# Splitting the softmax exponentials of a fused transformer kernel: four of twelve heads read from PSUM with a bias

## The chip, the cores and the metric

The kernel runs on one core of a Trainium2 chip. The metric is the device time of one execution in microseconds (us), smaller is better. TensorE multiplies and transposes, VectorE and ScalarE work element by element, GpSimd (POOL) does a few elementwise steps, and SyncE issues transfers. Matrix products land in PSUM, eight banks of 512 fp32 values per partition.

## What is computed

The reference chains three blocks on 16 samples, each of which has 64 image tokens and 32 text tokens, 96 in all, and a width of 192:

```
h = tok(x)                       # patches, FFN, window attention (12 heads, 64 tokens), FFN
h = concat(h, txt)               # 96 tokens
h = h + attn(layernorm(h))       # gated convolution, attention b (12 heads of 16), FFN
h = h + ffn(layernorm(h))        # attention c (12 heads of 64, gated), projection
```

In the attentions b and c, with 96 queries and 96 keys in each head:

```
scores = q @ k.T * scale
attn   = softmax(scores, axis=-1)     # exp(scale*(s - max)) / sum
out    = attn @ v
```

Everything is fp32. Softmax of c is multiplied by a gate per head.

## The kernel before

The 16 samples go in four groups of four. A group passes chain a (the token block and the convolution), b (attention and FFN) and c (gated attention). Chains d and e are twins of a and c on other buffers, for the first group's a and for group 2's c, so that groups overlap. The four samples of a group give units b_s.0 to b_s.3 (scores), b_e (exponentials), b_n (weights), b_pt (transposes of the weights) and b_o (outputs), and the same with c_ or e_ in front. With four groups in b and in c that makes 32 such units. `b_s.2:1` is sample 2 of group 1.

The order of the work is written out by hand in one list, `STEPS_TEXT`. Each engine walks the whole list and executes, strictly in order, its own part of each unit. Each product has PSUM banks, chosen from the same list; `=5` in it sets the first bank. A score unit takes three banks, four heads in each. Before TensorE writes a unit, it waits for the readers of all units that were in these banks last; `READ_BY` names for every unit the semaphore counts that show it was read.

A softmax unit of the kernel before:

- TensorE writes the scores of twelve heads (b: L1042, c: L1162).
- VectorE, `less_max`: maximum of each row and head (L1668, 96x1152), then the difference of scores and maximum, from PSUM to the tensor `pr` in SBUF (L1670, 96x1152). The second count of `b_sub` frees the banks.
- ScalarE, `numerators`: one Exp over `pr` in place, 96x1152, with the scale (L1343). In some places a table load for Exp stands ahead of it, as Gelu and Silu use others.
- VectorE, `weights`: sum (L1679), reciprocal (L1681), in c the gate (L1686), product (L1691).
- TensorE transposes the weights (L1052), ScalarE copies them to SBUF (L1349), TensorE multiplies with v (b: L1071, c: L1181).

Three stretches of the list matter below. In groups 0 and 1 of c:

```
c_s.0:0 a_f2.1:2 b_u.2:1 c_s.1:0 c_n.0:0 c_e.0:0 c_e.1:0 b_f1.0:1 c_n.1:0 b_f1.1:1=2
```

Here c_s.0 has banks 3 to 5 and c_s.1 has banks 2 to 4; ScalarE has in this order the copy of b_u.2 (L1291), then c_e.0. In the late chain:

```
e_s.2:2 e_o.0:2=2 e_v.2:2 e_pt.1:2=2 e_e.2:2 e_s.3:2=5 e_n.2:2 e_o.1:2=0 e_e.3:2 e_v.3:2 e_pr.0:2
```

Here e_s.2 and e_s.3 have the same banks, 5 to 7, and ScalarE has the copy of e_pt.1 (L1349) ahead of e_e.2. In the last group of c, c_s.2 and c_s.3 have the same banks, 3 to 5, with the copy of c_pt.1 ahead of c_e.2. In the other units the next product over the banks comes later in the list than the unit's own Exp, or ScalarE has little to do ahead of that Exp.

Of the kernel before, what the change touches and what calls it, by code (L numbers as in the profile page):

```python
# [28 lines left out]
N = NI + NT  # L29
# [12 lines left out]
ROOT_STEPS, POWER_STEPS = 10, 2  # L42
DVE_HEADS = 16


# [62 lines left out]
def units(text):  # L108
# [30 lines left out]
    "b_v": lambda k: [("b_vB", 1)],  # L139
    "b_s": lambda k: [("b_sub", 2 * k + 2)], "b_pt": lambda k: [("b_pT", k + 1)], "b_o": lambda k: [("b_oT", k + 1)],  # L140
    "b_pr": lambda k: [("x2_tm", k + 1)], "b_f1": lambda k: [("b_h", k + 1)],
    "b_f2": lambda k: [("h2_tm", k + 1)], "c_g": lambda k: [("g_step", 4)], "c_qk": lambda k: [("qk_raw", k + 1)],
    "c_qt": lambda k: [("c_qkT", k + 1)], "c_v": lambda k: [("c_v", k + 1)], "c_s": lambda k: [("c_sub", 2 * k + 2)],
    "c_pt": lambda k: [("c_pT", k + 1)], "c_o": lambda k: [("c_oT", k + 1)],
# [44 lines left out]
def narrow_first_units():  # L189
# [29 lines left out]
    "b_qT": 2, "b_kB": 4, "b_mid": 4, "proj_b": 1, "tproj_b": 1, "bias_cols": 1,  # L219
    "b_vB": 1, "b_sub": 8, "b_exp": 4, "b_pT": 4, "b_w": 12, "b_oT": 4, "x2_tm": 3,  # L220
    "hx": 2, "b_h": 2, "h2_tm": 3,
# [4 lines left out]
    "qkn": 3,  # L226
    "c_qkT": 3, "c_v": 4, "c_mid": 4, "c_sub": 8, "c_exp": 4, "c_pT": 4, "c_w": 16, "c_oT": 4, "out_tm": 3, "out_dma": 16,
}
# [38 lines left out]
def program(nc, xT, txtT, patchT, ident, peT, mask, prio, vec96, vec128, patch_b, tok_ff1, tok_ff2, tok_qkv, tok_proj,  # L267
            in_proj, out_proj, qkv, attn_proj, ffn1, ffn2, ffn2_b, cqkv, cproj, cproj_b, cgate, out):
    ctx = ExitStack()
    with ctx:  # L270
        def sb(name, shape):
            return ctx.enter_context(nc.sbuf_tensor(name, shape, F32))
# [111 lines left out]
        rec = sb("rec", [N, 2, NH])  # L384
        gr = sb("gr", [N, 2, NH])
        side_q = sb("side_q", [128, NH // 2 * TB])
        c_qT, = cut(side_q, (NH // 2, TB))
# [823 lines left out]
        def _(act):  # L1211
# [129 lines left out]
            def numerators(w, stage, s, head):  # L1341
                act.wait_ge(w.S[stage + "_sub"], w.upto(stage + "_sub", w.count(stage), 2 * s + 2))
                act.activation(w.y.pr[:, s % 2, :], w.y.pr[:, s % 2, :], ACT.Exp, scale=head ** -0.5)\  # L1343
                   .then_inc(w.S[stage + "_exp"], 1)

# [81 lines left out]
        def _(dve):  # L1427
# [235 lines left out]

            def less_max(w, stage, s):
                dve.wait_ge(fill_sem(w, (stage + "_s", s)), fill_count(w, (stage + "_s", s)))
                t = slot(w, (stage + "_s", s))[0:N, :, 0:4 * N].rearrange("p b (h k) -> p b h k", k=N)
                mx = smax[:, s % 2, :].rearrange("p (b h) -> p b h", b=3)
                dve.tensor_reduce(mx, t, AX.X, ALU.max).then_inc(w.S[stage + "_sub"], 1)  # L1668
                dve.wait_ge(w.S[stage + "_sub"], w.upto(stage + "_sub", w.count(stage), 2 * s + 1))
                dve.tensor_tensor(w.y.pr[:, s % 2, :].rearrange("p (b h k) -> p b h k", b=3, k=N), t,  # L1670
                                  mx.unsqueeze(3).to_broadcast([N, 3, 4, N]), ALU.subtract)\
                   .then_inc(w.S[stage + "_sub"], 1)

            def weights(w, stage, s):
                done, steps = stage + "_w", PER_GROUP[stage + "_w"] // GS

                e = w.y.pr[:, s % 2, :].rearrange("p (h k) -> p h k", k=N)
                dve.wait_ge(w.S[stage + "_exp"], w.upto(stage + "_exp", w.count(stage), s + 1))
                dve.tensor_reduce(psum[:, s % 2, :], e, AX.X, ALU.add).then_inc(w.S[done], 1)  # L1679
                dve.wait_ge(w.S[done], w.upto(done, w.count(stage), steps * s + 1))  # L1680
                dve.reciprocal(rec[:, s % 2, :], psum[:, s % 2, :]).then_inc(w.S[done], 1)  # L1681
                dve.wait_ge(w.S[done], w.upto(done, w.count(stage), steps * s + 2))
                factor = rec
                if stage == "c":
                    dve.wait_ge(w.S["gates"], w.upto("gates", w.count(stage)))
                    dve.tensor_tensor(gr[:, s % 2, :], rec[:, s % 2, :],  # L1686
                                      w.y.gates[:, s].rearrange("p o n -> p (o n)"), ALU.mult)\
                       .then_inc(w.S[done], 1)
# [164 lines left out]
            def a_tb(w, _):  # L1853
# [6 lines left out]
                           "a_pr": a_pr, "a_ht": a_ht, "a_u": a_u, "b_u": b_u, "c_u": c_u, "a_in": a_in, "a_cv": a_cv,  # L1860
                           "a_gt": a_gt, "a_out": a_out, "b_s": lambda w, s: less_max(w, "b", s), "b_n": lambda w, s: weights(w, "b", s),
                           "b_pr": b_pr, "b_f2": b_f2,
                           "c_g": c_g, "c_qk": c_qk, "c_s": lambda w, s: less_max(w, "c", s), 
                           "c_n": lambda w, s: weights(w, "c", s),
# [157 lines left out]
```

## Time and profile before

| | |
|---|---|
| median of 3 runs | 605.81 us (603.74 to 607.81) |
| the profiled run | 603.76 us |
| its span in the trace | 601.9 us |
| TensorE matmul busy | 542.8 us, 90% |
| TensorE weight loads | 410.2 us, 68% |
| VectorE busy | 428.6 us, 71% |
| ScalarE busy | 293.3 us, 49% |
| GpSimd busy | 93.7 us, 16% |
| mean granted TensorE clock | 0.957 of full |

How to read it: busy shares are averages over the span. The chain that ended last is found backwards from the last instruction, at each step to what released it. A group of instructions gives count, total busy time, mean duration of one, and how long its engine stood idle just ahead of it, with what ended the idleness. PEclk is the granted clock of TensorE, of 2.4 GHz.

### The profile page before, as it was taken

The page shows a single profiled execution, that of the slowest core. Times are in us where ns is not written, and L with a number is a line of the kernel's source. Part 1 is how long each engine was busy: PE and PEld are TensorE (multiplying, and loading weights), DVE is VectorE, ACT ScalarE, POOL GpSimd, SP SyncE. Part 2 cuts the span into 40 slices and gives each one's busy share as a digit, 9 for nine tenths or more (in the row PEclk, how much of TensorE's full clock was granted, in tenths as well). Part 3 has the DMA queues.
Part 4 walks back from the last instruction along what each step waited for, and adds up shares of the span by engine and source line. Part 5 has one row for each costly group of instructions (what it writes and reads, how often), then busy time and mean ns, then how long its engine had stood idle before and what let it go on. Part 6 is the DMA issues. An engine that isn't in the chain of part 4 may idle for free.

```text
span 601.9 us, 10570 instructions
## 1 busy us (share of the span) xinstructions
PE 542.8 (90%) x4337; PEld 410.2 (68%) x4337; DVE 428.6 (71%) x878; ACT 293.3 (49%) x392; POOL 93.7 (16%) x84
## 2 busy tenths in 40 slices
PE   5899989878988899999999899999959899989796
PEld 4666667566876666787876666786846667785575
DVE  3145787698668848877868848877739889849882
ACT  0234444635346456747346556747344557524552
POOL 6033200000210304210010304210000131012100
PEclk9799999958999999999998999999987999999798
DMA  9993010000000000100000000000000000000000
GB/s 212 293 213 100 1 60 1 7 1 2 1 1 1 2 1 9 47 7 2 2 20 1 1 1 2 1 2 1 2 20 2 1 0 2 1 22 0 2 1 21
DMA packets 12673, 15.99 MB, mean 27 GB/s; under 512 B 6235, under 2 KB 10048, under 8 KB 12240
## 3 DMA queue, kind: packets, MB, share of 16 engines
q1 hardware_dynamic: 9712, 12.71, 8.3%
q10 hardware_dynamic: 2400, 2.00, 1.1%
q0 software_dynamic: 512, 0.59, 0.6%
q8 instruction: 35, 0.57, 0.4%
q14 instruction: 14, 0.11, 0.1%
HBM read 14.11 MB, written 1.18 MB: 25 GB/s over the span
## 4 chain that ended last, share of the span: by engine, by line
PE 62%; DVE 23%; ACT 6%; issue 4%; POOL 2%; DMA 1%; ACTq 0%; DVEq 0%; POOLq 0%
PE ps L681 12%; PE ps L994 9%; PE ps L671 6%; PE ps L691 6%; PE ps L1052 5%; PE ps L814 4%; DVE smax L1668 3%; DVE pr L1670 3%; PE ps L772 3%; PE ps L1162 2%; DVE psum L1679 2%; PE ps L1042 2%; PE ps L1138 2%; PE ps L874 2%; DVE ss L1778 2%
## 5 line engine op out<-in xcount | busy, mean ns | idle before, releaser
L1668 DVE TENSOR_REDUCE smax<-ps 96x12 f32<-96x1152 f32 x32 | 43.2, 1349 | 29.0 <-PE ps L1042 17.3
L1343 ACT ACTIVATE pr<-pr 96x1152 f32<-96x1152 f32 x28 | 32.6, 1163 | 46.0 <-DVE pr L1670 46.0
L1052 PE MATMUL ps<-w_ident,pr 96*96 96x96 f32 x336 | 36.0, 261 | 7.1 <-DVE pr L1691 4.2
L1349 ACT ACTIVATE pT<-ps 96x1152 f32<-96x1152 f32 x28 | 31.5, 1126 | 18.8 <-PE ps L1052 18.8
L1052 PEld LDWEIGHTS ps<-w_ident,pr 96*96 96x96 f32 x336 | 30.8, 134 | 14.4 <-DVE pr L1691 7.4
L1679 DVE TENSOR_REDUCE psum<-pr 96x12 f32<-96x1152 f32 x28 | 37.5, 1341 | 1.9 <-ACT pr L1343 1.9
L1670 DVE TENSOR_TENSOR pr<-ps,smax 96x1152 f32<-96x1152 f32 x28 | 37.9, 1353 | 1.0
L1376 ACT ACTIVATE squares<-ps 128x1536 f32<-128x1536 f32 x12 | 17.4, 1451 | 29.3 <-PE ps L691 22.9
L671 PE MATMUL ps<-w_cqkv,side_c 128*96 128x384 f32 (+1 forms) x96 | 29.2, 530 | 1.7 <-DVE pr L1670 1.7
L1933 POOL TENSOR_TENSOR squares<-squares,qk_root 128x512 f32<-128x512 f32 x8 | 16.6, 2080 | 84.7 <-DVE qk_root L1469 84.7
L1042 PE MATMUL ps<-b_kB,heads 32*96 32x192 f32 x192 | 21.5, 393 | 8.0 <-ACT b_kB L1326 3.8
L1778 DVE TENSOR_REDUCE ss<-squares 128x24 f32<-128x1536 f32 x12 | 21.0, 1747 | 10.3 <-ACT squares L1376 10.3
L1907 POOL TENSOR_TENSOR side_wide<-attn,w_mask 128x1024 f32<-128x1024 f32 (+1 forms) x12 | 18.5, 1562 | 62.8 <-ACT attn L1240 56.2
L994 PE MATMUL ps<-w_ff,b_kB 128*128 128x192 f32 x144 | 25.1, 330 | 0.0
L681 PE MATMUL ps<-w_cqkv,side_c 128*128 128x512 f32 (+1 forms) x72 | 25.0, 492 | 0.0
L1042 PEld LDWEIGHTS ps<-b_kB,heads 32*96 32x96 f32 x192 | 15.2, 179 | 13.5 <-issue 6.9
L994 PEld LDWEIGHTS ps<-w_ff,b_kB 128*128 128x128 f32 x144 | 23.3, 190 | 1.0 <-issue 0.8
L1881 POOL TENSOR_TENSOR x_root<-x_root,minus_half 128x6 f32<-128x6 f32 (+1 forms) x6 | 6.5, 1091 | 108.7 <-DVE x_root L1568 68.9
L1691 DVE TENSOR_TENSOR pr<-pr,rec 96x1152 f32<-96x1152 f32 x16 | 21.7, 1354 | 0.6
L1232 ACT ACT_TABLE_LOAD x7 | 9.0, 1283 | 26.1 <-PE ps L691 26.0
L994 PE MATMUL ps<-w_cproj,b_kB 128*128 128x192 f32 x108 | 20.7, 344 | 0.7 <-ACT b_kB L1408 0.7
L1881 POOL TENSOR_TENSOR ln_root<-ln_root,minus_half 128x3 f32<-128x3 f32 x8 | 6.8, 853 | 86.8 <-DVE ln_root L1568 86.8
(353 smaller groups left out, 1311.8 us busy)
## 6 DMA issues: line engine op xcount, KB each, us to landing
x_in<-in_xT SPq DMA_DIRECT2D x3, 768.0 KB, 4.5
b_kB<-in_cqkv SPq DMA_DIRECT2D x1, 1152.0 KB
w_cqkv<-in_cqkv SPq DMA_DIRECT2D x1, 864.0 KB
out<-side_c ACTq DMA_DIRECT2D x3, 288.0 KB, 2.3
w_cqkv<-in_cqkv SPq DMA_DIRECT2D x1, 855.0 KB
heads<-in_xT ACTq DMA_DIRECT2D x3, 256.0 KB, 4.3
side_in<-in_patchT SPq DMA_DIRECT2D x3, 192.0 KB, 3.8
side_tok<-in_tok_ff SPq DMA_DIRECT2D x2, 288.0 KB, 6.8
```

The lines of the kernel that those rows point to most:

```text
L671: m = pe.matmul(out_ap, lhs(n, kc, r), rhs(n, kc, r), start=opens and banks[n] not in banks[:n], stop=closes and banks[n] not in banks[n + ...
L681: m = pe.matmul(out_ap, lhs, rhs, start=opens and bank not in [x[0] for x in wide[:n]], stop=closes and bank not in [x[0] for x in wide[n ...
L691: m = pe.matmul(out_ap, lhs(half, r), rhs(half, r), start=opens and part == 0, stop=closes and part == 1)
L994: m = pe.matmul(t[:, 0:D], lhs[:, kc, tile * 128:(tile + 1) * 128], rhs[:, kc, :], start=(kc == 0), stop=(kc == n_k - 1))
L1042: m = pe.matmul(t[0:N, bank, second * 2 * N:(second + 1) * 2 * N], b_qT[r, c, s * N:(s + 1) * N], b_kBv[r, :, c, s * N:(s + 1) * N], start ...
L1052: m = pe.transpose(t[0:N, h // 4, (h % 4) * N:(h % 4 + 1) * N], w.y.pr[:, s % 2, h * N:(h + 1) * N], w_ident[0:N, 0:N])
L1343: act.activation(w.y.pr[:, s % 2, :], w.y.pr[:, s % 2, :], ACT.Exp, scale=head ** -0.5)\
L1349: act.activation(w.y.pT[:, :, :].rearrange("p (b h) t -> p b (h t)", b=3), t[0:N, :, 0:4 * N], ACT.Copy)\
L1668: dve.tensor_reduce(mx, t, AX.X, ALU.max).then_inc(w.S[stage + "_sub"], 1)
L1670: dve.tensor_tensor(w.y.pr[:, s % 2, :].rearrange("p (b h k) -> p b h k", b=3, k=N), t, mx.unsqueeze(3).to_broadcast([N, 3, 4, N]), ALU.su ...
L1679: dve.tensor_reduce(psum[:, s % 2, :], e, AX.X, ALU.add).then_inc(w.S[done], 1)
L1778: dve.tensor_reduce(ss[:, :], sq.rearrange("p (h d) -> p h d", d=HD2), AX.X, ALU.add)\
```

## The change

The exponentials of heads 8 to 11 no longer pass through VectorE's difference. VectorE multiplies their maxima by minus the scale (a tensor_scalar of 96x4 into the new tensor `less`), and the difference covers heads 0 to 7. ScalarE reads heads 8 to 11 from the third PSUM bank of the scores, one activation of 96x96 each, with `less` as bias and the scale, and then takes the Exp of heads 0 to 7 in `pr`. ScalarE's first four wait only for the negation. The banks are free when both VectorE's difference and ScalarE's four have been done, so `READ_BY` of the scores has two entries. The sums wait for both parts of the exponentials. The counts per group are raised to match; the list of the order and the banks are the same.

```diff
+DVE_LESS = 8
-    "b_s": lambda k: [("b_sub", 2 * k + 2)], ...
+    "b_s": lambda k: [("b_sub", 3 * k + 3), ("b_exp", 2 * k + 1)], ...
-    "c_s": lambda k: [("c_sub", 2 * k + 2)],
+    "c_s": lambda k: [("c_sub", 3 * k + 3), ("c_exp", 2 * k + 1)],
-    "b_sub": 8, "b_exp": 4,          # the same for c
+    "b_sub": 12, "b_exp": 8,
+        less = sb("less", [N, 2, NH - DVE_LESS])
...
             def numerators(w, stage, s, head):
-                act.wait_ge(w.S[stage + "_sub"], w.upto(stage + "_sub", w.count(stage), 2 * s + 2))
-                act.activation(w.y.pr[:, s % 2, :], w.y.pr[:, s % 2, :], ACT.Exp, scale=head ** -0.5)\
-                   .then_inc(w.S[stage + "_exp"], 1)
+                act.wait_ge(w.S[stage + "_sub"], w.upto(stage + "_sub", w.count(stage), 3 * s + 2))
+                t = slot(w, (stage + "_s", s))
+                for h in range(DVE_LESS, NH):
+                    m = act.activation(w.y.pr[:, s % 2, h * N:(h + 1) * N], t[0:N, h // 4, h % 4 * N:(h % 4 + 1) * N], ACT.Exp,
+                                       scale=head ** -0.5, bias=less[:, s % 2, h - DVE_LESS:h - DVE_LESS + 1])
+                m.then_inc(w.S[stage + "_exp"], 1)
+                act.wait_ge(w.S[stage + "_sub"], w.upto(stage + "_sub", w.count(stage), 3 * s + 3))
+                part = w.y.pr[:, s % 2, 0:DVE_LESS * N]
+                act.activation(part, part, ACT.Exp, scale=head ** -0.5).then_inc(w.S[stage + "_exp"], 1)
...
                 dve.tensor_reduce(mx, t, AX.X, ALU.max).then_inc(w.S[stage + "_sub"], 1)
-                dve.wait_ge(w.S[stage + "_sub"], w.upto(stage + "_sub", w.count(stage), 2 * s + 1))
-                dve.tensor_tensor(w.y.pr[:, s % 2, :].rearrange("p (b h k) -> p b h k", b=3, k=N), t,
-                                  mx.unsqueeze(3).to_broadcast([N, 3, 4, N]), ALU.subtract)\
-                   .then_inc(w.S[stage + "_sub"], 1)
+                dve.wait_ge(w.S[stage + "_sub"], w.upto(stage + "_sub", w.count(stage), 3 * s + 1))
+                dve.tensor_scalar(less[:, s % 2, :], smax[:, s % 2, DVE_LESS:NH], -head ** -0.5, None, ALU.mult)\
+                   .then_inc(w.S[stage + "_sub"], 1)
+                b = DVE_LESS // 4
+                dve.tensor_tensor(w.y.pr[:, s % 2, 0:DVE_LESS * N].rearrange("p (b h k) -> p b h k", b=b, k=N), t[:, 0:b],
+                                  mx[:, 0:b].unsqueeze(3).to_broadcast([N, b, 4, N]), ALU.subtract)\
+                   .then_inc(w.S[stage + "_sub"], 1)
...
-                dve.wait_ge(w.S[stage + "_exp"], w.upto(stage + "_exp", w.count(stage), s + 1))
+                dve.wait_ge(w.S[stage + "_exp"], w.upto(stage + "_exp", w.count(stage), 2 * s + 2))
```

## Rows read from the trace of the kernel before

**Rows 1.** The page: busy time by engine, then the chain's shares by engine.

```profile
PE 542.8 (90%) x4337; PEld 410.2 (68%) x4337; DVE 428.6 (71%) x878; ACT 293.3 (49%) x392; POOL 93.7 (16%) x84
...
PE 62%; DVE 23%; ACT 6%; issue 4%; POOL 2%; DMA 1%; ACTq 0%; DVEq 0%; POOLq 0%
```

**Rows 2.** Groups by form: busy us, mean ns of one, idle us before, releaser.

```profile
L1670 DVE TENSOR_TENSOR pr<-ps,smax 96x1152 f32<-96x1152 f32 x28 | 37.9, 1353 | 1.0
...
L1343 ACT ACTIVATE pr<-pr 96x1152 f32<-96x1152 f32 x28 | 32.6, 1163 | 46.0 <-DVE pr L1670 46.0
...
L1232 ACT ACTIVATE side_wide<-ps,v_bias 128x256 f32<-128x256 f32 x36 | 13.8, 482 | 5.7 <-PE ps L681 4.7 <-PE ps L691 1.0
...
L1362 ACT ACTIVATE b_kB<-ps,v_bias 128x384 f32<-128x384 f32 x24 | 12.0, 584 | 4.5 <-PE ps L681 2.3 <-PE ps L691 2.2
...
L1539 DVE TENSOR_TENSOR attn<-ps,a_max 128x768 f32<-128x768 f32 x6 | 5.7, 958 | 0.2
...
L1258 ACT ACTIVATE attn<-attn 128x768 f32<-128x768 f32 x6 | 5.0, 840 | 10.5 <-DVE attn L1539 10.5
...
L1367 ACT ACTIVATE gsm<-gsm 96x56 f32<-96x56 f32 x4 | 1.0, 249 | 4.8 <-DVE gsm L1728 4.8
```

**Rows 3.** Timeline, two small steps on VectorE: start us, us, engine line, operation.

```profile
106.39 0.17 DVE L1568 TENSOR_SCALAR x_root<-x_mv 128x3 f32<-128x3 f32 x1
106.46 0.16 DVE L1571 TENSOR_SCALAR x_root<-x_mv 128x3 f32<-128x3 f32 x1
```

**Rows 4.** Chain in order of time: first and last of its 14 differences.

```profile
114.88 1.35 DVE pr L1670
...
583.52 1.37 DVE pr L1670
```

**Rows 5.** Timeline 245 to 252, group 0: around the second scores of c.

```profile
245.00 2.30 ACT L1232 ACTIVATE side_wide<-ps,v_bias 128x256 f32<-128x256 f32 x6 [1.10 <-PE ps L681]
...
247.59 1.35 DVE L1670 TENSOR_TENSOR pr<-ps,smax 96x1152 f32<-96x1152 f32 x1
...
249.53 1.26 PE L1162 MATMUL ps<-side_k,side_q 64*96 64x96 f32 x24
249.64 0.67 ACT L1291 ACTIVATE bT<-ps,v_split 128x384 f32<-128x384 f32 x1 [2.33 <-PE ps L734]
...
250.33 1.28 ACT L1343 ACT_TABLE_LOAD   x1
...
251.62 1.16 ACT L1343 ACTIVATE pr<-pr 96x1152 f32<-96x1152 f32 x1
```

**Rows 6.** Stretches: length, busy PE, PEld, DVE, ACT, POOL; granted clock; DMA.

```profile
119.00:123.00 4.00, 1.84 (x21) 1.55 (x18) 3.93 (x4) 2.21 (x4) 0.00 (x0) 0.93 0.02 4
123.00:140.00 17.00, 15.04 (x110) 11.37 (x108) 15.81 (x21) 7.57 (x10) 0.00 (x0) 0.52 0.00 0
247.00:257.00 10.00, 10.00 (x80) 7.77 (x78) 9.09 (x11) 6.78 (x8) 0.00 (x0) 1.00 0.01 2
```

**Rows 7.** Timeline 384 to 386, group 1: the same place.

```profile
384.34 1.26 PE L1162 MATMUL ps<-side_k,side_q 64*96 64x96 f32 x24
...
385.14 1.28 ACT L1343 ACT_TABLE_LOAD   x1
```

**Rows 8.** Timeline 516 to 520: around e_s.3.

```profile
518.57 1.26 PE L1162 MATMUL ps<-side_wide,attn 64*96 64x96 f32 x24
518.67 1.13 ACT L1349 ACTIVATE side_tff<-ps 96x1152 f32<-96x1152 f32 x1 [0.31 <-PE ps L1052]
519.70 1.15 ACT L1343 ACTIVATE side_tok<-side_tok 96x1152 f32<-96x1152 f32 x1
```

**Rows 9.** Timeline near the end: a sum that waited for ScalarE's Exp.

```profile
579.02 1.35 DVE L1679 TENSOR_REDUCE psum<-pr 96x12 f32<-96x1152 f32 x1 [1.66 <-ACT pr L1343]
```

**Rows 10.** Timeline: the same eight matmuls at either level of the clock.

```profile
275.58 2.28 PE L671 MATMUL ps<-w_cqkv,side_c 64*96 64x384 f32 x8
...
565.98 4.00 PE L671 MATMUL ps<-w_cqkv,side_c 64*96 64x384 f32 x8 [1.72 <-DVE pr L1670]
```

More of the change, by code:

```diff
@@ L139 @@
     "b_v": lambda k: [("b_vB", 1)],
-    "b_s": lambda k: [("b_sub", 2 * k + 2)], "b_pt": lambda k: [("b_pT", k + 1)], "b_o": lambda k: [("b_oT", k + 1)],
+    "b_s": lambda k: [("b_sub", 3 * k + 3), ("b_exp", 2 * k + 1)], "b_pt": lambda k: [("b_pT", k + 1)], "b_o": lambda k: [("b_oT", k + 1)],
     "b_pr": lambda k: [("x2_tm", k + 1)], "b_f1": lambda k: [("b_h", k + 1)],
     "b_f2": lambda k: [("h2_tm", k + 1)], "c_g": lambda k: [("g_step", 4)], "c_qk": lambda k: [("qk_raw", k + 1)],
-    "c_qt": lambda k: [("c_qkT", k + 1)], "c_v": lambda k: [("c_v", k + 1)], "c_s": lambda k: [("c_sub", 2 * k + 2)],
+    "c_qt": lambda k: [("c_qkT", k + 1)], "c_v": lambda k: [("c_v", k + 1)], "c_s": lambda k: [("c_sub", 3 * k + 3), ("c_exp", 2 * k + 1)],
     "c_pt": lambda k: [("c_pT", k + 1)], "c_o": lambda k: [("c_oT", k + 1)],
@@ L219 @@
     "b_qT": 2, "b_kB": 4, "b_mid": 4, "proj_b": 1, "tproj_b": 1, "bias_cols": 1,
-    "b_vB": 1, "b_sub": 8, "b_exp": 4, "b_pT": 4, "b_w": 12, "b_oT": 4, "x2_tm": 3,
+    "b_vB": 1, "b_sub": 12, "b_exp": 8, "b_pT": 4, "b_w": 12, "b_oT": 4, "x2_tm": 3,
     "hx": 2, "b_h": 2, "h2_tm": 3,
@@ L226 @@
     "qkn": 3,
-    "c_qkT": 3, "c_v": 4, "c_mid": 4, "c_sub": 8, "c_exp": 4, "c_pT": 4, "c_w": 16, "c_oT": 4, "out_tm": 3, "out_dma": 16,
+    "c_qkT": 3, "c_v": 4, "c_mid": 4, "c_sub": 12, "c_exp": 8, "c_pT": 4, "c_w": 16, "c_oT": 4, "out_tm": 3, "out_dma": 16,
 }
@@ L1662, in sum_and_norm, with less_max @@
                     normalise(w, "ln_u", u2, x, w.x.mv["ln_mv"], w.x.root["ln_root"][:, 1, 0:TILES_B])
-            def less_max(w, stage, s):
+            def less_max(w, stage, s, head):
                 dve.wait_ge(fill_sem(w, (stage + "_s", s)), fill_count(w, (stage + "_s", s)))
@@ L1860, in _ @@
                            "a_pr": a_pr, "a_ht": a_ht, "a_u": a_u, "b_u": b_u, "c_u": c_u, "a_in": a_in, "a_cv": a_cv,
-                           "a_gt": a_gt, "a_out": a_out, "b_s": lambda w, s: less_max(w, "b", s), "b_n": lambda w, s: weights(w, "b", s),
+                           "a_gt": a_gt, "a_out": a_out, "b_s": lambda w, s: less_max(w, "b", s, HD), "b_n": lambda w, s: weights(w, "b", s),
                            "b_pr": b_pr, "b_f2": b_f2,
-                           "c_g": c_g, "c_qk": c_qk, "c_s": lambda w, s: less_max(w, "c", s),
+                           "c_g": c_g, "c_qk": c_qk, "c_s": lambda w, s: less_max(w, "c", s, HD2),
                            "c_n": lambda w, s: weights(w, "c", s),
```

## The prediction

> **What bounds the kernel now.** I read the busy shares first. TensorE is busy for 90% of the span, VectorE for 71%, ScalarE for 49% [rows 1]. The chain that ended last goes 62% through TensorE, 23% through VectorE and 6% through ScalarE [rows 1]. So TensorE sets the time wherever its queue is fed, and each hole in its queue is paid at once. VectorE sets it only inside the softmax bursts. ScalarE has room in total, so what counts there is when its instructions come, not how many there are.
>
> Next, the groups of instructions with their shapes. A softmax unit has a maximum and then a difference (1353 ns) on VectorE, and one Exp of 96x1152 (1163 ns) on ScalarE. There are 32 units; the rows show 28 of each, and the four units of the late chain use other tensors. Ahead of the 28 Exps ScalarE idled 46.0 us, all of it for the difference, or 1.6 us each [rows 2]. An Exp that starts before the difference can fill exactly that hole.
>
> Last, I went through the order list and the PSUM places for every score unit, asking which unit of TensorE comes next over its banks, and where ScalarE's turn for this Exp stands relative to it. Before, VectorE alone gave the banks back. After, ScalarE must too, and it is strictly in order. In most units ScalarE is idle then. In three it is not.
>
> **Cost on VectorE.** The difference shrinks to 96x768. The nearest row, the same operation from PSUM on 128x768, takes 958 ns [rows 2], so 0.39 us goes. Added is the tensor_scalar that negates and scales four maxima. A tensor_scalar of three elements takes 0.17 us, but the next one starts 0.07 us after it when it needn't wait [rows 3], and the new difference doesn't wait for it. Net: 0.39 - 0.07 = 0.32 us less per unit, 10.2 us less over 32 units. The bound on the other side is a negation that overlaps nothing: 0.39 - 0.17 = 0.22.
>
> How much reaches the end is read from the chain: 14 differences lie in it, the first at 114.88, the last at 583.52 [rows 4]. Ten are followed by VectorE's own next instruction: 10 x 0.32 = -3.2 us. Three release TensorE, one the Exp.
>
> **Cost on ScalarE.** Four Exps of 96x96 from PSUM with a bias pointer are in no row. Gelu from PSUM with a bias pointer takes 482 ns at 256 elements and 584 ns at 384 [rows 2], so 0.8 ns per element, and 96 would take 354 ns. Six of the former run in 2.30 us [rows 5], not 6 x 0.48 = 2.89, so neighbours overlap by 0.12. Four then take 3 x 0.23 + 0.35 = 1.05 us. The lower bound is Exp of 96x56 without a pointer, 249 ns [rows 2], overlapped alike: 0.65 us. The upper is four 482s with no overlap: 1.93 us. I take 1.05, because the shape, source and pointer are those of the Gelu rows. The remaining 96x768 Exp takes 840 ns by the 128x768 row [rows 2]. ScalarE's busy time rises by 1.05 + 0.84 - 1.16 = 0.7 us per unit, or 23 us in all, mostly in the 46 us of idle time.
>
> The Trainium skill ("ScalarE: Activation LUTs", What ACT_TABLE_LOAD costs) speaks against small activations: about 280 ns fixed with a pointer bias plus 0.833 ns per element, back-to-back ones overlapping by 93 ns. By that four would take an estimated 1.16 us, and three stalls below would grow by 0.11 us each.
>
> Where ScalarE is idle, counted from the end of the maximum: before, the banks are free after 1.35 us and the Exp is done at 1.35 + 1.16 = 2.51. After, the negation ends at 0.17, the four Exps at 0.17 + 1.05 = 1.22, the difference of eight heads meanwhile at 0.07 + 0.96 = 1.03, and the large Exp at 1.22 + 0.84 = 2.06. The banks come back 0.1 us sooner (three times in the chain: -0.3), and the Exp ends 0.45 us sooner, which covers nothing where VectorE is the later one. Nothing queued on ScalarE behind it is delayed there. If ScalarE is busy instead, the 0.7 us are paid.
>
> **Three places where ScalarE comes late.** In group 0 the second scores of stage c lie over two banks of the first, and TensorE writes them at 249.53; the first ones' difference started at 247.59 and so had freed them at 248.94. ScalarE's turn for c_e.0 comes only after b_u.2: it copies at 249.64, loads the Exp table from 250.33 to 251.61, and only then starts the Exp [rows 5]. After, four Exps end at 251.62 + 1.05 = 252.67, and TensorE can start c_s.1 about 3.15 us later than now. Behind it in TensorE's queue wait b_f1 and all that follows; VectorE waits for the new scores too. Nothing covers it, since TensorE is busy for all 10.00 us from 247 to 257 [rows 6]. Group 1 repeats this with scores at 384.34 and a table load at 385.14 [rows 7]. Sum: +6.3 us (bounds 0.65 and 1.93: +5.5 to +8.1).
>
> In the late chain (e), e_s.3 takes the very banks of e_s.2. TensorE writes it at 518.57, but e_e.2 stands behind ScalarE's copy of e_pt.1, which runs from 518.67; Exp starts at 519.70 [rows 8]. After, the banks are free at 520.75: +2.2 us (1.8 to 3.1). Behind it in TensorE's queue stand e_o.1, e_v.3 and e_pr.0.
>
> In the last group's c_s.2, ScalarE's Exp is late by its pT copy as well, and the sum on VectorE waited 1.66 us for it [rows 9]. Split, it ends 1.05 + 0.84 - 0.1 - 1.16 = 0.6 us later, of which c_s.3's sooner Exp returns 0.4: +0.2.
>
> Sum: -3.2 - 0.3 + 6.3 + 2.2 + 0.2 = **+5.2 us**.
>
> **The clock on top.** TensorE was busy 1.84 us of 119 to 123, and then ran from 123 to 140 at a granted clock of 0.52, about 1.2 GHz [rows 6]. The same eight matmuls take 2.28 us at the high level and 4.00 us after a hole near 565 [rows 10]: 1.7 us per such piece. Two new holes of 3.15 us stand in work that is now dense, so each probably costs one piece: +3.4. Against that, the hole of about 2.2 us near 120 shrinks by two differences (0.64 us) and may no longer drop the clock; I set -1.4 for it. Net +2.0.
>
> The span was 601.9 us, its run 603.76, so 1.86 us lie outside; the median of the runs shown is 605.81, 2.05 above that run. I add the change to the median: 605.8 + 5.2 + 2.0 = **613.0 us**.
>
> **Rivals.**
>
> A, the forecast: three waits for banks behind ScalarE outweigh VectorE's gain. 611 without any clock loss (0.25), 613 to 615 with one or two pieces lost (0.47). For it: the rows above and an order that is fixed. Against it: nothing but the sizes.
>
> B, it is dearer: the activations take the upper bound, so the three stalls come to 11.2, and the clock falls after all three and lasts longer, as from 123 to 140. 605.8 - 3.5 + 0.2 + 11.2 + 3 x 1.7 = 618.8, say up to 621. Chance 0.10. For it: a half-clock stretch of 17 us exists. With my central stalls and the clock lost after all three, and nothing given back near 120, the sum is 605.8 + 5.2 + 5.1 = 616.1; that case is inside A's range. The Trainium skill ("TensorE: Matmul & The Clock Gate", Part 1) has the throttled clock as the default state, which activity releases, and so leans to this dearer case.
>
> C, the holes are swallowed: TensorE's later waits for VectorE shrink by what it stood still. Then 605.8 - 3.5 + 0.2 = 602.5. Chance 0.13. It decides once less than 3.3 us of the 8.5 reach the end. Against it: the chain behind both places goes on through TensorE, and VectorE itself waits for the late scores.
>
> D, the other side: VectorE is the real bound, so all 32 units save 0.32 us, and the bank waits are hidden. 605.8 - 10.2 = 595.6, faster. It needs VectorE to be the pacer outside the bursts, where the chain has it at 23% only; it decides if more than half of the 32 differences bind and the stalls stay under 4 us. Chance 0.05.
>
> **Numbers.** About 1% (6 us) is what a measurement of this kernel can tell from no change. Slower by over 1% is above 611.9: most of the 0.47, a third of the 0.25, all of B: 0.60. Faster by over 1% is D and a little of C: 0.06. Same: 0.34. The range from 604.0 to 620.0 leaves out D, most of C and the end of B. A's own range is 609 to 617.
>
> **What would show it.** (1) The difference near 0.96 us, 32 negations of about 0.17. (2) 128 small Exps of about 0.35 us, overlapping. (3) TensorE idle for about 3 us ahead of c_s.1 of groups 0 and 1 (line with 64x96 weights, some 250 and 385 us in), and 2 us ahead of e_s.3, released by ScalarE's Exp. (4) A low granted clock right behind the first two. (5) VectorE's busy time down by some 10 us, ScalarE's up by 23. I am wrong if TensorE doesn't idle at those three places, if later holes close by as much, or if small Exps take under 0.2 us each.

## The result, and the profile after

| | before | after |
|---|---|---|
| median, us (18 runs of each, taken beside each other) | 607.48 | 614.72 |
| lowest and highest, us | 602.75, 612.94 | 609.81, 620.51 |
| ratio after to before, 95% interval | | 1.0116 (1.0087 to 1.0145) |
| profiled run: span, us | 601.9 | 611.0 |

The kernel became 1.2% slower, about 7.1 us on the median of before. The forecast was 613.0 us, or +7.2 on the median of before that it started from (605.81). The other 1.7 us to 614.72 is the median of before itself, which came out at 607.48 beside this result. The change in the profiled spans, 9.1 us, is larger, but single runs of one kernel lie some 10 us apart, as the table shows. So positions are read from the profiles and sizes from the ratios. Medians take all runs, here and below; ratios leave out the runs of a kernel that lie over 1.5% above its fastest.

The page of the changed kernel, busy time by engine and then the chain's shares. It answers to [rows 1].

```profile
PE 541.4 (89%) x4337; PEld 407.0 (67%) x4337; DVE 419.0 (69%) x910; ACT 312.3 (51%) x520; POOL 94.5 (15%) x84
...
PE 62%; DVE 15%; ACT 8%; SPq 5%; issue 3%; DMA 3%; POOL 2%; ACTq 0%; DVEq 0%; POOLq 0%
```

VectorE has 9.6 us less work and ScalarE 19.0 us more. TensorE has the same 4337 matmuls and is busy 1.4 us less, yet the span is longer: outside its busy time it now spends 69.6 us, where before spent 59.1 (span less busy time). So the time went into standing still, not into work. VectorE's share of the chain fell from 23% to 15%, which is far more than 9.6 us of a span of 611: the path now runs through other work.

The groups of instructions by form, of the changed kernel (busy us, mean ns, idle us before and its releaser). They answer to the first two of [rows 2].

```profile
L1348 ACT ACTIVATE pr<-ps,less 96x96 f32<-96x96 f32 x112 | 28.6, 333 | 27.9 <-DVE less L1679 27.9
L1682 DVE TENSOR_TENSOR pr<-ps,smax 96x768 f32<-96x768 f32 x28 | 26.5, 946 | 0.0
...
L1353 ACT ACTIVATE pr<-pr 96x768 f32<-96x768 f32 x28 | 23.7, 845 | 0.0
...
L1679 DVE TENSOR_SCALAR less<-smax 96x4 f32<-96x4 f32 x32 | 5.9, 183 | 1.1
```

The difference takes 946 ns (958 was taken), a small Exp 333 ns (354), the large Exp 845 ns (840). The idle time ahead of ScalarE's Exps fell from 46.0 us to 27.9. The small Exps start in what had been a hole, as intended.

The timeline of group 0 of the changed kernel, from the difference of the first scores to TensorE's second ones. It answers to [rows 5].

```profile
248.72 0.17 DVE L1679 TENSOR_SCALAR less<-smax 96x4 f32<-96x4 f32 x1
248.79 0.95 DVE L1682 TENSOR_TENSOR pr<-ps,smax 96x768 f32<-96x768 f32 x1
...
250.76 0.67 ACT L1293 ACTIVATE bT<-ps,v_split 128x384 f32<-128x384 f32 x1 [2.33 <-PE ps L736]
...
251.45 1.28 ACT L1348 ACT_TABLE_LOAD   x1
252.75 1.02 ACT L1348 ACTIVATE pr<-ps,less 96x96 f32<-96x96 f32 x4
253.66 0.84 ACT L1353 ACTIVATE pr<-pr 96x768 f32<-96x768 f32 x1
253.91 2.22 PE L1164 MATMUL ps<-side_k,side_q 64*96 64x96 f32 x24 [3.19 <-ACT pr L1348]
```

VectorE is done with the eight heads at 249.74. The bank of heads 8 to 11 is ScalarE's to free. ScalarE idles 2.33 us for TensorE's b_u, copies bT, loads a table, and only then takes the four heads. TensorE waits 3.19 us for the last of them. VectorE waits for the same scores: its next maximum can only follow the matmuls.

Group 1 does the same, and e_s.3 in the late chain likewise, there behind ScalarE's copy of e_pt.1. The timeline of the changed kernel at these places answers to [rows 7, 8].

```profile
389.48 1.28 ACT L1348 ACT_TABLE_LOAD   x1
390.78 1.02 ACT L1348 ACTIVATE pr<-ps,less 96x96 f32<-96x96 f32 x4
...
391.94 1.26 PE L1164 MATMUL ps<-side_k,side_q 64*96 64x96 f32 x24 [3.19 <-ACT pr L1348]
...
526.26 1.13 ACT L1358 ACTIVATE side_tff<-ps 96x1152 f32<-96x1152 f32 x1 [0.31 <-PE ps L1054]
527.29 1.01 ACT L1348 ACTIVATE side_tok<-ps,less 96x96 f32<-96x96 f32 x4
...
528.45 1.26 PE L1164 MATMUL ps<-side_wide,attn 64*96 64x96 f32 x24 [2.22 <-ACT side_tok L1348]
```

The three waits are 3.19, 3.19 and 2.22 us, 8.6 us together.

The table by stretch of the changed kernel: the hole and what follows it in group 0, then in group 1, then the stretches that answer to [rows 6] (length, busy PE, PEld, DVE, ACT, POOL, granted clock, DMA share, GB/s).

```profile
251.00:254.00 3.00, 0.09 (x2) 0.12 (x3) 0.44 (x1) 2.97 (x7) 0.00 (x0) 0.99 0.00 0
254.00:257.50 3.50, 3.50 (x36) 3.50 (x36) 1.33 (x1) 0.50 (x1) 0.00 (x0) 0.52 0.00 0
389.00:392.00 3.00, 0.06 (x2) 0.09 (x3) 0.47 (x1) 2.97 (x7) 0.00 (x0) 1.00 0.00 0
392.00:395.50 3.50, 3.50 (x40) 2.78 (x41) 2.22 (x3) 1.20 (x4) 0.00 (x0) 1.00 0.00 0
...
119.00:124.00 5.00, 3.55 (x21) 2.52 (x20) 4.86 (x7) 2.34 (x6) 0.00 (x0) 0.81 0.00 0
124.00:140.00 16.00, 12.82 (x115) 9.58 (x114) 14.49 (x21) 8.90 (x18) 0.00 (x0) 0.72 0.01 2
```

Both holes look alike: TensorE does under 0.1 us of work in 3 us and ScalarE is busy throughout. Behind the first the granted clock is 0.52, about 1.2 GHz, behind the second 1.00, 2.4 GHz. Near 120 the clock still falls, now in pieces (0.72 on average over 124 to 140, against 0.52 before).

A running comparison of the same TensorE matmul in both traces shows where the span grew. Both kernels have the same 4337 matmuls in the same order, so each row is one matmul: its start in before, its start in the changed kernel, and the difference.

| place | before | after | offset |
|---|---|---|---|
| last matmul ahead of c_s.1, group 0 | 249.33 | 250.45 | +1.1 |
| c_s.1, group 0 | 249.53 | 253.91 | +4.4 |
| FFN near 256 | 255.58 | 261.56 | +6.0 |
| last matmul ahead of c_s.1, group 1 | 384.14 | 388.48 | +4.3 |
| c_s.1, group 1 | 384.34 | 391.94 | +7.6 |
| last matmul ahead of e_s.3 | 518.39 | 525.98 | +7.6 |
| e_s.3 | 518.57 | 528.45 | +9.9 |
| near 547 | 546.81 | 557.99 | +11.2 |
| near 570 | 569.81 | 577.75 | +7.9 |
| last outputs of c | 595.00 | 604.07 | +9.1 |

At one matmul in each of the three places the offset jumps, by 3.3, 3.3 and 2.3 us: 8.8 us of the 9.1 by which the span grew. No other wait of TensorE changed by more than 1.2 us, and none of the three jumps is given back by a shorter wait right behind it. Among the other movements the largest are pieces at half clock in one profile or the other: +1.6 right behind c_s.1 of group 0 and +1.6 near 543, where the changed kernel's profile ran slow, and -1.7 near 320 and -1.6 at 566 [rows 10], where before's did.

### The profile page after: what moved, and what is told of

The parts are those of the page before. It is cut to its first block, busy times and chain, and to the rows that moved or that the text cites. A ratio compares the mean times of both kernels' runs of the same rounds, so it can differ in the third digit from the quotient of the medians.

```text
span 611.0 us, 10745 instructions
## 1 busy us (share of the span) xinstructions
PE 541.4 (89%) x4337; PEld 407.0 (67%) x4337; DVE 419.0 (69%) x910; ACT 312.3 (51%) x520; POOL 94.5 (15%) x84
## 4 chain that ended last, share of the span: by engine, by line
PE 62%; DVE 15%; ACT 8%; SPq 5%; issue 3%; DMA 3%; POOL 2%; ACTq 0%; DVEq 0%; POOLq 0%
PE ps L683 14%; PE ps L996 10%; PE ps L693 7%; PE ps L673 6%; PE ps L1054 5%; SPq L560 3%; DMA w_cproj<-in_cproj 3%; DVE smax L1677 3%; PE ps L1164 3%; PE ps L816 3%; PE ps L1183 2%; PE ps L1140 2%; PE ps L876 2%; PE ps L1044 2%; DVE pr L1703 2%
## 5 line engine op out<-in xcount | busy, mean ns | idle before, releaser
L1348 ACT ACTIVATE pr<-ps,less 96x96 f32<-96x96 f32 x112 | 28.6, 333 | 27.9 <-DVE less L1679 27.9
L673 PE MATMUL ps<-w_cqkv,side_c 128*96 128x384 f32 (+1 forms) x96 | 27.6, 505 | 0.9 <-ACT pr L1348 0.9
L1044 PE MATMUL ps<-b_kB,heads 32*96 32x192 f32 x192 | 20.0, 361 | 8.6 <-ACT b_kB L1328 3.8
L1682 DVE TENSOR_TENSOR pr<-ps,smax 96x768 f32<-96x768 f32 x28 | 26.5, 946 | 0.0
L683 PE MATMUL ps<-w_cqkv,side_c 128*128 128x512 f32 (+1 forms) x72 | 26.3, 512 | 0.0
L1353 ACT ACTIVATE pr<-pr 96x768 f32<-96x768 f32 x28 | 23.7, 845 | 0.0
L1044 PEld LDWEIGHTS ps<-b_kB,heads 32*96 32x96 f32 x192 | 13.7, 161 | 14.0 <-issue 7.2
L1164 PE MATMUL ps<-side_k,side_q 64*96 64x96 f32 x288 | 16.1, 261 | 7.2 <-ACT pr L1348 6.4
L683 PE MATMUL ps<-xlT,side_in 128*128 128x384 f32 (+1 forms) x64 | 21.0, 480 | 1.3 <-ACT pr L1348 1.3
```

The lines of the kernel that those rows point to most:

```text
L673: m = pe.matmul(out_ap, lhs(n, kc, r), rhs(n, kc, r), start=opens and banks[n] not in banks[:n], stop=closes and banks[n] not in banks[n + ...
L683: m = pe.matmul(out_ap, lhs, rhs, start=opens and bank not in [x[0] for x in wide[:n]], stop=closes and bank not in [x[0] for x in wide[n ...
L1044: m = pe.matmul(t[0:N, bank, second * 2 * N:(second + 1) * 2 * N], b_qT[r, c, s * N:(s + 1) * N], b_kBv[r, :, c, s * N:(s + 1) * N], start ...
L1164: m = pe.matmul(t[0:N, at // 4, (at % 4) * N:(at % 4 + 1) * N], w.y.c_qT[r, n, s * N:(s + 1) * N], w.y.c_kT[r, n, s * N:(s + 1) * N], star ...
L1348: m = act.activation(w.y.pr[:, s % 2, h * N:(h + 1) * N], t[0:N, h // 4, h % 4 * N:(h % 4 + 1) * N], ACT.Exp, scale=head ** -0.5, bias=les ...
```

## The experiments

All ratios are to the kernel before, timed beside each one on the same chip. Its medians there were 607.81, 608.38 and 608.16 us. The theory is that of the forecast: three TensorE waits for banks that ScalarE frees late cost more than VectorE's saving. The main rivals were that VectorE paces the kernel, that the holes are swallowed, and that 128 small activations are dear in themselves.

| run | what it is | median us | ratio (95%) |
|---|---|---|---|
| e1_three_whole | changed, but three units as before | 605.46 | 0.9955 (0.9913 to 0.9998) |
| e2_held | before, with the three waits only | 618.94 | 1.0189 (1.0138 to 1.0241) |
| e3_eight_only | before, difference of eight heads | 603.75 | 0.9952 (0.9921 to 0.9982) |
| e4_order | changed, c_e.0 ahead of b_u.2 | 608.00 | 1.0000 (0.9962 to 1.0038) |
| e5_order_late | e4 and e_e.2 ahead of e_pt.1 | 600.89 | 0.9885 (0.9833 to 0.9937) |
| e6_whole_tail | e1 and c_e.2 ahead of c_pt.1, last group | 603.02 | 0.9899 (0.9865 to 0.9932) |
| e7_eight_heads | changed, eight heads on ScalarE | 633.51 | 1.0392 (1.0325 to 1.0459) |
| e8_before_tail | before, e6's move of order alone | 608.62 | 0.9984 (0.9948 to 1.0021) |
| e9_order_tail | e5 and e6's move of order | 603.84 | 0.9952 (0.9918 to 0.9987) |
| e10_before_order | before, e5's order | 607.47 | 1.0022 (0.9993 to 1.0051) |
| e11_order_again | e5, unedited | 603.69 | 0.9950 (0.9909 to 0.9990) |
| e12_after_again | changed kernel, unedited | 618.38 | 1.0142 (1.0077 to 1.0207) |

**Take the change away at three of 32 places (e1).** In c_s.0 of groups 0 and 1 and in e_s.2 VectorE takes the difference of all twelve heads again (its part of the edit is left out below), one Exp follows, and TensorE doesn't wait for that Exp. The other 29 units stay split.

```diff
+WHOLE = (('c_s', 0, 0), ('c_s', 0, 1), ('e_s', 2, 2))
...
+                    if (name, k, group) in WHOLE and "exp" in read:
+                        continue
...
             def numerators(w, stage, s, head):
+                if w.unit((stage + "_s", s)) in WHOLE:
+                    act.wait_ge(w.S[stage + "_sub"], w.upto(stage + "_sub", w.count(stage), 3 * s + 3))
+                    act.activation(w.y.pr[:, s % 2, :], w.y.pr[:, s % 2, :], ACT.Exp, scale=head ** -0.5)\
+                       .then_inc(w.S[stage + "_exp"], 2)
+                    return
...
```

> The changed kernel, with three of its 32 units as before: c_s.0 of groups 0 and 1 and e_s.2 of the late chain (VectorE takes the difference of twelve heads, ScalarE one Exp of 96x1152, and the banks are free after the difference). Theory 1, the cost is three late bank releases: TensorE's holes of 3.2, 3.2 and 2.2 us vanish with the clock loss behind the first, and what is left is VectorE's saving, so about 3 us faster than the kernel before, ratio 0.995. Rival 1, ScalarE's 0.7 us more per unit is the cost wherever it falls: 29 of 32 units still pay, so about 29/32 of the loss, ratio 1.010. Rival 2, VectorE's saving never reaches the end: ratio 1.000.

The timeline of e1 at the place in group 0: the full difference, and then c_s.1 with no wait for a bank in its row.

```profile
252.58 1.35 DVE L1688 TENSOR_TENSOR pr<-ps,smax 96x1152 f32<-96x1152 f32 x1
...
254.45 0.75 PE L1167 MATMUL ps<-side_k,side_q 64*96 64x96 f32 x12
```

Three units out of 32 turn +1.2% into -0.45%. That is also the price of the other 29: split, they save 2.7 us (0.1 to 5.3). The activations aren't dear in themselves.

**Add only the three waits to before (e2).** TensorE waits at the three places for before's own whole Exp, although it doesn't need to. No softmax instruction changes.

```diff
+HELD = (('c_s', 0, 0), ('c_s', 0, 1), ('e_s', 2, 2))
...
-                for read, n in READ_BY[name](k):
+                held = [(name[0] + "_exp", k + 1)] if (name, k, group) in HELD and name[0] == "c" else \
+                    [("late_c_exp", k + 1)] if (name, k, group) in HELD else []
+                for read, n in READ_BY[name](k) + held:
```

> The kernel before, with one thing added: before TensorE writes over c_s.0 (groups 0 and 1) and e_s.2, it waits for their Exp too, the single one of 96x1152. No small Exp, no negation, VectorE as before. Theory 1: Exp ends at 252.78 where c_s.1 started at 249.53, so holes of about 3.25, 3.25 and 2.3 us, 8.8 us in all, and 1.7 us where the clock falls behind one: 9 to 12 us slower than before, ratio 1.015 to 1.020. Rival, the waits are absorbed by later ones and the loss comes from the small Exps: ratio 1.000 to 1.004.

The timeline of e2 at the three places:

```profile
263.14 1.26 PE L1165 MATMUL ps<-side_k,side_q 64*96 64x96 f32 x24 [3.33 <-ACT pr L1346]
...
402.56 2.24 PE L1165 MATMUL ps<-side_k,side_q 64*96 64x96 f32 x24 [3.33 <-ACT pr L1346]
...
543.51 1.26 PE L1165 MATMUL ps<-side_wide,attn 64*96 64x96 f32 x24 [2.36 <-ACT side_tok L1346]
```

Each hole is 0.14 us longer than in the changed kernel, which is the one Exp of 1.16 us [rows 2] against four of 1.02. They sum to 9.0 us, and the kernel is 11.5 us slower (8.4 to 14.6). A wait that costs nothing is excluded, and so is one that later work swallows. What lies above 9.0, 2.5 us (-0.6 to +5.6), may be the clock's part; the interval doesn't tell it from nothing. With e1 the change is accounted for: +11.5 - 2.7 = +8.8, where the change itself measured +7.1 and, in e12, +8.6.

**VectorE's saving alone (e3).** The difference covers eight heads. The maximum isn't taken off heads 8 to 11, and the one Exp goes over whatever the tile holds there (it is cleared once at the start, VectorE's one instruction more). There is no negation and no small Exp. The result is therefore no softmax; the run gives a price alone.

```diff
+            dve.memset(pr[:, :, :], 0.0)
...
-                dve.tensor_tensor(w.y.pr[:, s % 2, :].rearrange("p (b h k) -> p b h k", b=3, k=N), t,
-                                  mx.unsqueeze(3).to_broadcast([N, 3, 4, N]), ALU.subtract)\
+                dve.tensor_tensor(w.y.pr[:, s % 2, 0:8 * N].rearrange("p (b h k) -> p b h k", b=2, k=N), t[:, 0:2],
+                                  mx[:, 0:2].unsqueeze(3).to_broadcast([N, 2, 4, N]), ALU.subtract)\
```

> The kernel before, with VectorE's difference on eight heads and nothing in its place: heads 8 to 11 get no maximum taken off (ScalarE's single Exp of 96x1152 takes what lies in the buffer, cleared once at the start). It prices the shorter difference alone, 0.40 us less in each of 32 units, with the same bank releases. Theory 1: only the ten differences followed by VectorE's own next step, and three that release TensorE, reach the end: 13 x 0.4 = 5 us faster, ratio 0.991 to 0.994. Rival, VectorE bounds the kernel: 32 x 0.4 = 12.8 us faster, ratio 0.979. Rival, nothing reaches the end: 1.000.

The page of e3, busy time by engine:

```profile
PE 541.2 (90%) x4337; PEld 407.8 (68%) x4337; DVE 418.1 (70%) x879; ACT 293.2 (49%) x392; POOL 95.5 (16%) x84
```

VectorE lost 10.5 us of work, and the end moved by 2.9 us (1.1 to 4.8). This is the fall of rival D: if VectorE set the time, the end would have moved by all of it. It also sizes the prize: taking this much off VectorE is worth some 3 us, at most 4.8, and the change set three holes of 8.6 us against it.

**Move ScalarE's turn (e4, e5).** If the waits come from where the Exp stands in the order, moving it repairs them with the split left whole. e4 puts c_e.0 ahead of b_u.2 in groups 0 and 1 (group 0's line stands for both); e5 puts e_e.2 ahead of e_pt.1 as well.

```diff
-c_s.0:0 a_f2.1:2 b_u.2:1 c_s.1:0 c_n.0:0 c_e.0:0 c_e.1:0
+c_s.0:0 a_f2.1:2 c_e.0:0 b_u.2:1 c_s.1:0 c_n.0:0 c_e.1:0
...
-e_v.2:2 e_pt.1:2=2 e_e.2:2 e_s.3:2=5
+e_v.2:2 e_e.2:2 e_pt.1:2=2 e_s.3:2=5
```

> The changed kernel with one move in the order list, in groups 0 and 1: c_e.0 stands ahead of b_u.2, so that ScalarE takes the Exps of the first scores before it copies b_u.2. Theory 1: the holes ahead of c_s.1 in both groups (3.2 us each) nearly vanish and the clock stays; b_u.2's copy comes up to 1 us later, of which b_f1 may feel 0.5 us. So 6 to 8 us faster than the changed kernel, ratio to before 0.998 to 1.003. Rival, ScalarE's greater load is the cost: a move of work within ScalarE gives nothing, ratio 1.010 to 1.012.

> The kernel of e4 (c_e.0 ahead of b_u.2) with the same move in the late chain: e_e.2 ahead of e_pt.1, so that ScalarE takes the Exps of e_s.2 before the copy of e_pt.1. Theory 1: the hole of 2.2 us ahead of e_s.3 shrinks to under 1 us, but the copy of e_pt.1 comes about 1.5 us later and e_o.1 may wait for it: 1 to 2 us faster than e4 (ratio to before 1.000), so 0.997. Rival, e4's rest is not a bank wait: 1.000.

The timeline of e4, c_s.1 of both groups and then e_s.3, which e4 left alone:

```profile
257.06 1.26 PE L1164 MATMUL ps<-side_k,side_q 64*96 64x96 f32 x24 [0.17 <-ACT pr L1348]
...
390.61 1.26 PE L1164 MATMUL ps<-side_k,side_q 64*96 64x96 f32 x24 [0.17 <-ACT pr L1348]
...
527.27 1.26 PE L1164 MATMUL ps<-side_wide,attn 64*96 64x96 f32 x24 [2.22 <-ACT side_tok L1348]
```

The timeline of e5, group 0 and then e_s.3:

```profile
246.21 1.28 ACT L1348 ACT_TABLE_LOAD   x1
246.49 0.17 DVE L1679 TENSOR_SCALAR less<-smax 96x4 f32<-96x4 f32 x1
...
247.50 1.02 ACT L1348 ACTIVATE pr<-ps,less 96x96 f32<-96x96 f32 x4
...
248.67 1.26 PE L1164 MATMUL ps<-side_k,side_q 64*96 64x96 f32 x24 [0.17 <-ACT pr L1348]
...
518.03 0.85 ACT L1353 ACTIVATE side_tok<-side_tok 96x768 f32<-96x768 f32 x1
518.27 1.13 PEld L1164 LDWEIGHTS ps<-side_wide,attn 64*96 64x96 f32 x24 [0.95 <-issue]
518.30 1.26 PE L1164 MATMUL ps<-side_wide,attn 64*96 64x96 f32 x24 [0.78 <-ACT side_tok L1348]
```

The table load now starts before the maxima are ready, in time that ScalarE had idle, and the banks come back 3 us sooner after the negation (246.49 to 248.52 here, 248.72 to 253.77 in the changed kernel). The hole of 3.19 us shrinks to 0.17, that of 2.22 to 0.78. e4 stands level with before, as one hole of 2.2 us and a saving of about 3 should. e5 is faster than before, by 1.1% here.

**Is it the order by itself, and does it repeat (e10, e11, e12)?** e10 is before with e5's order. e11 and e12 are e5 and the changed kernel once more, unedited.

> The kernel before, one Exp and the difference of twelve heads, with e5's three moves in the order list alone. Theory 1: banks were never held by ScalarE here, so the moves take away no wait of TensorE; the copy of b_u.2 behind a 1.16 us Exp and the copy of e_pt.1 come later. Ratio 1.000 to 1.003, so e5's gain needs the split and the order together. Rival, the order is what gains: about 0.99.

> The kernel of e5 once more, beside the changed kernel and the kernel before on one chip. Theory 1 adds up to before minus VectorE's 3 to 4 us, ratio 0.990 to 0.995; 0.9885 was on six runs only. Rival, its gain was chance of the clock: 1.000.

> The changed kernel once more, unedited, for the same chip as the three others: 1.009 to 1.015, and a second profile, in which the holes ahead of c_s.1 (3.2 us, twice) and e_s.3 (2.2 us) must be the same, while the places where the clock falls may differ.

Before gains nothing from the order (1.0022, 0.9993 to 1.0051): its banks didn't depend on ScalarE. The order is worth something only beside the split. e5's kernel came out at 0.9885 in six runs and 0.9950 in twelve, so the better kernel gains 0.5 to 1%; I don't claim more than half a per cent. The repeat of the changed kernel is slower again, 1.4%. The timeline of e12 at c_s.1 of groups 0 and 1:

```profile
259.49 0.75 PE L1164 MATMUL ps<-side_k,side_q 64*96 64x96 f32 x12 [3.19 <-ACT pr L1348]
...
397.52 2.24 PE L1164 MATMUL ps<-side_k,side_q 64*96 64x96 f32 x24 [3.19 <-ACT pr L1348]
```

The holes are the same to the hundredth of a microsecond. The level of the clock behind them isn't: the first profile of the changed kernel had a slow piece behind the first hole alone. Here the clock is low behind both, at once behind the second (24 matmuls in 2.24 us), and 1 us late behind the first (0.53 from 260.4 to 264).

**More of the same (e7).** Eight heads go to ScalarE, four stay.

```diff
-DVE_LESS = 8
+DVE_LESS = 4
```

> The changed kernel with the split at four heads on VectorE and eight on ScalarE: the difference covers 96x384, eight small Exps run before the large one of 96x384. Theory 1: VectorE saves another 0.4 us per unit, of which ten count (4 us), while each of the three late bank releases and each of the three prompt ones comes four small Exps later, 4 x 0.228 = 0.9 us, and late units end 0.5 us later: -4.0 + 5.5 + 0.5 = 2 us slower than the changed kernel, ratio to before 1.013 to 1.018. Rival, VectorE's work is what bounds: 12 us faster than the changed kernel, ratio 0.99.

This missed, and by a lot: 1.0392, some 24 us. The timeline of e7, two of the three old places, and then some of those that had been prompt:

```profile
258.13 2.24 PE L1164 MATMUL ps<-side_k,side_q 64*96 64x96 f32 x24 [4.09 <-ACT pr L1348]
...
540.87 2.24 PE L1164 MATMUL ps<-side_wide,attn 64*96 64x96 f32 x24 [3.13 <-ACT side_tok L1348]
...
122.10 2.18 PE L683 MATMUL ps<-xlT,side_in 128*128 128x384 f32 x8 [1.61 <-DVE less L1679]
...
202.55 1.17 PE L1054 MATMUL ps<-w_ident,pr 96*96 96x96 f32 x12 [1.44 <-ACT pr L1348]
...
331.22 4.51 PE L683 MATMUL ps<-x0T,side_tok 128*128 128x256 f32 x12 [0.86 <-ACT pr L1348]
...
604.80 1.26 PE L1164 MATMUL ps<-side_k,side_q 64*96 64x96 f32 x24 [1.02 <-ACT pr L1348]
```

The three known holes grew by 0.9 us each, which four more Exps at 0.23 us give. But the releases at prompt places turned late too: 1.44 us ahead of the transposes at 202.55, where the changed kernel waits 0.53 and before 0.66. Eight small Exps take 7 x 0.23 + 0.35 = 1.96 us behind a negation of 0.17, so the banks are free 2.1 us after the maximum, against 1.35 in before. With four heads the split is 0.1 us ahead of the whole difference at such a place, with eight it is 0.8 us behind, and a place that waits on ScalarE pays that. In e7's timeline 18 rows have TensorE released by such an Exp or by the negation. Their waits sum to 27.2 us, against 13.8 us in the nine such rows of the changed kernel. Some waits for VectorE became shorter in return, so this isn't the loss itself. That is read from the page of e7:

```profile
PE 551.4 (88%) x4337; PEld 416.0 (66%) x4337; DVE 408.3 (65%) x910; ACT 330.2 (52%) x648; POOL 95.2 (15%) x84
```

The span is 629.9 us, 18.9 more than the changed kernel's. TensorE's time outside its busy time is 78.5 us against 69.6, so 8.9 us are standing still. The other 10.0 us are the same matmuls taking longer, at a mean granted clock of 0.940 against 0.958. Over e7's six runs the clock was 0.937, over the runs of before beside them 0.953. So about half of what e7 loses beyond the changed kernel came with the clock, which the expectation had left out.

**A move at the tail (e6, e8, e9).** In the last group, c_s.2's Exp is late by the copy of pT. These put c_e.2 ahead of c_pt.1: e6 in e1, e8 in before, e9 in e5.

```diff
-c_n.2:3 c_pt.1:3 c_e.2:3 c_v.2:3=6
+c_n.2:3 c_e.2:3 c_pt.1:3 c_v.2:3=6
```

> The kernel of e1 (three units as before, 29 split) with c_e.2 ahead of c_pt.1 in the last group, where VectorE's sum waited 1.66 us for ScalarE's late Exp. Theory 1: the Exps start some 0.5 us after their negation, the sum no longer waits, and the copy of c_pt.1 is covered by c_v.2 and c_s.3 on TensorE: about 1.3 us faster than e1's 0.9955, so 0.993. Rival, the copy of c_pt.1 becomes the wait: 0.996 or more.

> The kernel before with only c_e.2 ahead of c_pt.1 in the last group: it separates that move from the split. Theory 1: the difference of c_s.2 ends at 577.36 and Exp starts there instead of 577.84, so the sum on VectorE starts at 578.55 instead of 579.02: 0.5 us at most, ratio 0.999. If the move is worth as much here as in e6, the split has no part in it.

> The kernel of e5 (split, c_e.0 ahead of b_u.2 in groups 0 and 1, e_e.2 ahead of e_pt.1) with c_e.2 ahead of c_pt.1 in the last group as in e6. Theory 1: e5 plus about 1 us, ratio to before 0.987. Rival, the move is nothing: as e11.

e6 is 0.6% below e1, but e8 lies within its interval of before, and e9 (0.9952) equals e11 (0.9950), the same kernel without the move. I read this as no gain that can be told from the scatter. Whether e6 is really better than e1, which was timed on another chip, stays open.

## Why the forecast came out as it did

**Which place costs, and why: as forecast.** The three places named are the three where the offset jumps, and e1 and e2 show from both sides that they alone make the sign. Forecast were 3.15, 3.15 and 2.2 us; the rows have 3.19, 3.19 and 2.22. The sizes were this close because each was a time already in the trace (the end of the table load, the end of the copy) plus a short new term.

**The small Exps: 1.05 us forecast, 1.02 measured.** Four of 333 ns start 0.23 us apart, so the price from the Gelu rows with a bias pointer [rows 2, 5] held, and neither bound (0.65, 1.93) was near. The Trainium skill ("ScalarE: Activation LUTs", What ACT_TABLE_LOAD costs) leads to an estimated 360 ns for one and 1.16 us for four; the trace lies below both, by 27 ns and 0.14 us.

**VectorE: -10.2 us of work forecast, -9.6 measured; -3.5 us at the end forecast, -2.9 and -2.7 measured** (e3, e1). The reading behind the -3.5 was off. The chain of before holds 15 differences with that of the late chain at 521.26. VectorE's own next instruction follows 13 of them; only one, at 564.48, releases TensorE directly, and one the Exp. By the forecast's own rule 13 x 0.32 + 0.1 = 4.3 us should have reached the end. Less does: for e3, at 0.40 us per unit, the rule gives 5.2 us, and its interval ends at 4.8. So that the term came out near is luck in part, and the chain's count is an upper size here. Some 30% of the saving reached the end.

**ScalarE's busy time: +23 us forecast, +19.0 measured.** This term was mis-sized. It was 0.7 us per unit, from 1.05 + 0.84 - 1.16; the rows give 1.02 + 0.845 - 1.16 = 0.70, that is 22.6 us over 32 units. The page's busy time counts overlapping instructions once, and a large Exp starts 0.11 us before the last small one is done (252.75 + 1.02 = 253.77, start 253.66), which takes off 32 x 0.11 = 3.5 us. Nothing hung on it.

**The prompt releases and the tail: right in sign, small in size.** The prompt wait near 200 is 0.53 us against 0.66, so 0.13 sooner for 0.1 forecast. At the tail the sum on VectorE waits 2.21 us where before waited 1.66 [rows 9], 0.55 later for 0.6 forecast. The timeline of the changed kernel there:

```profile
586.52 1.01 ACT L1348 ACTIVATE pr<-ps,less 96x96 f32<-96x96 f32 x4
587.41 0.85 ACT L1353 ACTIVATE pr<-pr 96x768 f32<-96x768 f32 x1
588.30 1.35 DVE L1691 TENSOR_REDUCE psum<-pr 96x12 f32<-96x1152 f32 x1 [2.21 <-ACT pr L1353]
```

**The clock: the step that missed.** Forecast were one half-clock piece behind each of the two long holes (+3.4) and 1.4 us back near 120, so +2.0. In the profile only one of the two holes has its piece, worth 1.6 us, and near 120 nothing comes back (offset +0.9 us at 111, +1.0 at 142): the clock fell in two shorter pieces instead of one. Over the whole span the changed kernel lost nothing to the clock. Its mean is 0.958 against 0.957, and its matmuls were busy 1.4 us less. The runs agree: the mean granted clock is 0.9555 over the 18 runs of the changed kernel and 0.9534 over the 81 runs of before beside the experiments, though those were on other chips. Two microseconds more at half clock would have lowered it by an estimated 0.003 (4 us at 0.5 in 611). What the forecast treated as fixed by the size of a hole is partly chance from run to run.

**Luck in the number.** Without the clock, the forecast's terms give +5.2 us. The measured ones give -2.8 (e1, e3) + 8.6 (the three waits) = +5.8 us. The ratio says +7.1 us (5.3 to 8.8), which holds 5.8 with no clock term at all. The +2.0 for the clock stands where the rows leave 0.6 us of terms that were too low and 1.3 us within the interval, so the 613.0 is closer than its parts.

**The rivals.** B (dear activations, 618.8) falls with the 1.02 us. C (holes swallowed) falls with e2. D (VectorE is the bound) falls with e3. Its idea, that work taken off VectorE is worth having, holds for the third of it that is on the path, once the holes are gone (e5).

## What to carry to other kernels

When work moves to a second engine, ask of each buffer that the engine now reads who is waiting to overwrite it, and where the engine's turn stands in its own strict order. Its busy share doesn't answer this: ScalarE stood at 49%, and three late turns out of 32 outweighed all that was saved. List the places, price each by the time already in the trace at which that engine could start, and move the turns before giving up the split. The size of the split matters too: where the new reader starts at once, it gave the banks back 0.1 us before the old reader with four heads and 0.8 us after it with eight.

## What was not expected of the hardware

An equal hole doesn't always drop TensorE's clock. Behind 3.19 us of waiting the changed kernel ran at 0.52 in group 0 and at 1.00 in group 1; in e12 the clock fell behind both (0.53 from 260.4 to 264, 0.58 from 397.5 to 401). In e2, with holes of 3.33 us, it was 1.00 behind the first (263 to 270) and 0.50 behind the second (402.5 to 406). The wait near 166, 2.75 us in before and 2.74 in the changed kernel, is followed by these stretches (the table by stretch, before first, then the changed kernel):

```profile
169.00:175.00 6.00, 5.88 (x46) 4.87 (x45) 4.14 (x18) 3.03 (x5) 0.47 (x1) 1.00 0.00 0
```

```profile
169.00:175.00 6.00, 5.96 (x42) 5.58 (x43) 2.46 (x8) 2.69 (x4) 1.43 (x1) 0.75 0.00 0
```

The granted clock is 1.00 in one and 0.75 in the other, and the offset between the two traces grew by 1.1 us there (168.01 to 169.04, then 174.32 to 176.44), with no part of the change near it. e1's profile lost some 4.5 us between there and 185. In all 14 profiles this wait is 2.74 or 2.75 us; over the 7 us behind it the clock was 1.00 in seven of them and 0.54 to 0.80 in the other seven. The time goes with it: of the 29 runs of before beside e10 to e12, the fastest (601.11 us) had a mean clock of 0.965 and the slowest (617.11) 0.945. So a sum of the clock's pieces from one profile shouldn't be trusted to better than some 5 us.
